# A shifted-window attention block in which two strips of neighbouring images become one unit of work

**Profile.** The page is one execution under the profiler, slowest core; times in us unless marked ns, Lnnn a source line. Parts: engine busy times, 40 slices in busy tenths (PEclk is TensorE's granted clock), DMA queues, the critical chain, the costliest instruction groups (busy, mean ns, idle before and its releaser), DMA issues.

```text
span 3334.6 us, 154729 instructions
## 1 busy us (share of the span) xinstructions
PE 3043.9 (91%) x60592; PEld 2116.8 (63%) x60592; DVE 2680.7 (80%) x7717; ACT 2350.4 (70%) x5123; POOL 1944.9 (58%) x2953
## 2 busy tenths in 40 slices
PE   3899999999999999999999999999999999999997
PEld 3566666666666666666666666666666666666665
DVE  4787888887888888888878888888888888888885
ACT  2677767776767776776777677777677767767774
POOL 1465566565656656665655665666565566556654
PEclk9999999999999999999999999999999999999999
DMA  2121221221222122121212212212222221222121
GB/s 46 16 28 25 28 28 25 28 28 25 26 28 27 25 27 28 25 28 25 28 25 28 28 25 28 28 25 28 27 26 26 27 28 24 28 26 27 25 28 17
DMA packets 848648, 89.20 MB, mean 27 GB/s; under 512 B 846704, under 2 KB 847536, under 8 KB 847984
## 3 DMA queue, kind: packets, MB, share of 16 engines
q1 hardware_dynamic: 843776, 77.23, 19.2%
q10 hardware_dynamic: 4208, 2.48, 0.3%
HBM read 41.01 MB, written 38.54 MB: 24 GB/s over the span
## 4 chain that ended last, share of the span: by engine, by line
PE 48%; DVE 24%; POOL 15%; issue 8%; ACT 4%; ACTq 1%; DVEq 0%; DMA 0%; POOLq 0%
PE ps L330 26%; PE ps L351 6%; PE ps L472 6%; POOL rstd L1061 6%; PE ps L494 5%; POOL logits L1111 5%; DVE stats L839 4%; DVE x L898 3%; POOL h_lo L1105 3%; DVE row_sum L938 3%; ACT expd L734 2%; DVE logits L926 2%; DVE x_a L966 2%; DVE row_max L933 2%; DVE v_lo_sb L917 2%
## 5 line engine op out<-in xcount | busy, mean ns | idle before, releaser
L727 ACT ACTIVATE gelu<-ps,bias 128x392 f32<-128x392 f32 x768 | 451.7, 588 | 673.7 <-PE ps L330 666.0
L1105 POOL TENSOR_TENSOR h_lo<-gelu,h_hi 128x392 f16<-128x392 f32 x384 | 356.8, 929 | 911.8 <-DVE h_hi L956 911.5
L1111 POOL TENSOR_TENSOR logits<-logits,row_max 128x392 f32<-128x392 f32 x384 | 318.0, 842 | 213.8 <-DVE row_max L933 213.8
L864 DVE TENSOR_TENSOR pt_lo_sb<-ps,pt_hi_sb 128x294 f16<-128x294 f32 x512 | 224.8, 460 | 234.8 <-ACT pt_hi_sb L661 230.9
L1118 POOL TENSOR_TENSOR probs<-expd,row_inv 128x392 f32<-128x392 f32 x384 | 318.5, 844 | 126.4 <-DVE row_inv L943 126.4
L1061 POOL TENSOR_TENSOR rstd<-var,power_sb 98x4 f32<-98x4 f32 x256 | 345.2, 1348 | 20.0
L740 ACT ACT_TABLE_LOAD x256 | 328.4, 1283 | 25.7 <-issue 21.3
L330 PE MATMUL ps<-x2a_hi,wa_hi 128*128 128x392 f16 x768 | 258.2, 336 | 78.0 <-DVE x L898 75.8
L839 DVE BATCH_NORM_STATS2 stats<-ps 98x6 f32<-98x192 f32 x1024 | 316.3, 349 | 12.9 <-PE ps L375 12.8
L956 DVE CAST h_hi<-gelu 128x392 f16<-128x392 f32 x768 | 262.7, 356 | 24.5 <-ACT gelu L727 19.4
L539 PE MATMUL ps<-h_hi,w_hi 128*128 128x392 f16 x768 | 251.9, 328 | 19.3 <-POOL h_lo L1105 14.8
(11 more groups left out here) (170 smaller groups left out, 10600.2 us busy)
## 6 DMA issues: line engine op xcount, KB each, us to landing
xa<-in_x SPq DMA_DIRECT2D x128, 106.0 KB
out_dram<-out_a SPq DMA_DIRECT2D x128, 106.0 KB
xa<-in_x SPq DMA_DIRECT2D x128, 79.5 KB
out_dram<-out_a SPq DMA_DIRECT2D x128, 79.5 KB
xb<-in_x SPq DMA_DIRECT2D x128, 28.0 KB
out_dram<-out_b SPq DMA_DIRECT2D x128, 28.0 KB
xb<-in_x SPq DMA_DIRECT2D x128, 25.0 KB
out_dram<-out_b SPq DMA_DIRECT2D x128, 25.0 KB
```

The lines of the kernel that those rows point to most:

```text
L727: act.activation(gelu[:, j, :], bank("f1", j)[:, 0:T], ACT.Gelu, bias=bias[:, BF1 + j:BF1 + j + 1], scale=1.0 / W_SCALE).then_inc(gelu_don ...
L1105: pool.tensor_tensor(h_lo[:, j, :], gelu[:, j, :], h_hi[:, j, :], ALU.subtract).then_inc(h_odd, 1)
L1111: pool.tensor_tensor(rows, rows, row_max[:, p, :].unsqueeze(2) .to_broadcast([128, NW, N]), ALU.subtract).then_inc(s_shifted, 1)
```

**Timings so far.**

| what | value |
| --- | --- |
| measured time, median of 3 | 3325.91 us |
| the profiled execution's own time | 3336.34 us |
| span of its trace | 3334.6 us |
| TensorE (PE) busy | 3043.9 us, 91% of the span, 60592 matmuls |
| VectorE (DVE) busy | 2680.7 us, 80%, 7717 instructions |
| ScalarE (ACT) busy | 2350.4 us, 70%, 5123 instructions |
| GpSimd (POOL) busy | 1944.9 us, 58%, 2953 instructions |
| chain of waits, share by engine | PE 48%, DVE 24%, POOL 15%, issue 8%, ACT 4% |
| main DMA queue | 843776 packets, 19.2% of the 16 engines' time |
| granted TensorE clock | 0.99 of full speed |

**Reference program.**

```python
B, C, H, W = x.shape                      # 16, 192, 56, 56
x = jnp.transpose(x, (0, 2, 3, 1))
shortcut = x
xn = _ln(x, norm1_g, norm1_b)
xs = jnp.roll(xn, (-SHIFT, -SHIFT), axis=(1, 2))          # SHIFT = 3
xw = xs.reshape(B, H // WS, WS, W // WS, WS, C).transpose(0, 1, 3, 2, 4, 5).reshape(-1, N, C)
qkv = (xw @ qkv_w.T + qkv_b).reshape(-1, N, 3, HEADS, HD) # N = 49, 6 heads of 32
q, k, v = (qkv[:, :, 0], qkv[:, :, 1], qkv[:, :, 2])
attn = jnp.einsum('bnhd,bmhd->bhnm', q * SCALE, k) + rpb[None]
attn = attn.reshape(B, nW, HEADS, N, N) + mask[None, :, None]
attn = jax.nn.softmax(attn.reshape(-1, HEADS, N, N), axis=-1)
out = jnp.einsum('bhnm,bmhd->bnhd', attn, v).reshape(-1, N, C)
out = out @ proj_w.T + proj_b
...
x = shortcut + out                                        # after the windows are put back
h = _ln(x, norm2_g, norm2_b)
h = jax.nn.gelu(h @ fc1_w.T + fc1_b, approximate=False)   # 192 -> 768
x = x + (h @ fc2_w.T + fc2_b)                             # 768 -> 192
```

**Patch.** Two strips that stand at the same height of two neighbouring images are now one unit, and there are 64 units. Channels 128 to 191 of the two images share one tile, image 0 on partitions 0 to 63 and image 1 on partitions 64 to 127, each with all 392 columns. The products with 64 output channels now have one matmul per image with 392 columns where they had one per half strip with 196 columns. Nearly every tile exists once per image of the pair. The lists of steps of all engines and the list of banks are written anew for the longer iteration; the distances of the stages stay 0 to 3 iterations, which are now iterations of a pair. The input tiles xa and xb, which were double by strip, hold one pair and are loaded again when it has been copied out. The kernel switches the activation table twice in an iteration, as before. In the lists of steps below (TensorE, the start of VectorE, GpSimd) only the lines of the new version are given, those with a blank in the first column are common to both.

```diff
-STRIPS = B * ROWS
-PLAIN = B * (ROWS - 1)
+PAIRS = B * ROWS // 2
+PLAIN = B * (ROWS - 1) // 2
...
-        xa = [sb(f"xa{i}", [CA, WS, W]) for i in range(2)]
-        xb = [sb(f"xb{i}", [128, WS, HALFW]) for i in range(2)]
-        xw_a = [sb(f"xw_a{i}", [CA, T]) for i in range(2)]
-        xw_b = [sb(f"xw_b{i}", [128, TH]) for i in range(2)]
-        stats1, mv1 = sb("stats1", [128, NPAIR, 6]), sb("mv1", [128, NPAIR, 2])
-        var1, rstd1, shift1 = sb("var1", [128, 4]), sb("rstd1", [128, 4]), sb("shift1", [128, 4])
-        xn_tok = sb("xn_tok", [128, 2, 2 * C])
-        xna_hi, xna_lo = sb("xna_hi", [CA, NPAIR, 2, NP], f16), sb("xna_lo", [CA, NPAIR, 2, NP], f16)
-        xn3 = sb("xn3", [128, NPAIR, 2, NP], f16)
-        q_hi, q_lo = sb("q_hi", [128, T], f16), sb("q_lo", [128, T], f16)
-        k_hi, k_lo = sb("k_hi", [128, T], f16), sb("k_lo", [128, T], f16)
-        q45_hi, q45_lo = sb("q45_hi", [128, TH], f16), sb("q45_lo", [128, TH], f16)
-        k45_hi, k45_lo = sb("k45_hi", [128, TH], f16), sb("k45_lo", [128, TH], f16)
-        v_hi, v_lo = sb("v_hi_sb", [128, NPAIR, C], f16), sb("v_lo_sb", [128, NPAIR, C], f16)
+        xa, xb = [sb(f"xa{i}", [CA, WS, W]) for i in range(2)], sb("xb", [128, WS, W])
+        xw_a = [[sb(f"xw_a{i}{j}", [CA, T]) for j in range(2)] for i in range(2)]
+        xw_b = [sb(f"xw_b{i}", [128, T]) for i in range(2)]
+        stats1, mv1 = sb("stats1", [128, 2 * NPAIR, 6]), sb("mv1", [128, 2 * NPAIR, 2])
...
-        ORDER = [("pt", 2, 2, 2), ("f1", 1, 7, 3), ("o", 0, 3, 2), ("o", 1, 4, 2), ("pt", 3, 0, 2),
-                 ("qk", 0, 1, 1), ("qk", 1, 2, 1), ("f1", 2, 5, 3), ("qk", 2, 7, 1),
-                 ("f1", 3, 1, 3), ("pj", 1, 2, 2), ("pj", 0, 0, 2), ("s", 0, 1, 1), ("s", 2, 3, 1),
-                 ("s", 1, 2, 1), ("t2", 0, 4, 2), ("t2", 1, 0, 2), ("f1", 4, 5, 3), ("t1", 0, 7, 0),
-                 ("f1", 5, 1, 3), ("t1", 1, 5, 0), ("f2", 0, 6, 3), ("v", 0, 4, 1), ("n2", 0, 0, 2),
-                 ("n2", 1, 1, 2), ("v", 1, 2, 1), ("f2", 1, 3, 3), ("f1", 0, 1, 2), ("nt", 0, 0, 0),
-                 ("nt", 1, 6, 0), ("pt", 0, 3, 1), ("pt", 1, 5, 1)]
+        TURN = ((0, 0), (0, 1), (0, 2), (1, 1), (1, 0), (1, 2))
+        ORDER = [("f", 0, 4, 3), ("f", 1, 7, 3), ("f", 2, 6, 3), ("nt", 0, 3, 1), ("nt", 1, 1, 1),
+                 ("f", 3, 5, 3), ("nt", 2, 0, 1), ("f", 4, 4, 3), ("pt", 0, 2, 2), ("pt", 1, 6, 2),
+                 ("f", 5, 5, 3), ("pt", 2, 7, 2), ("f", 6, 4, 3), ("f", 7, 3, 3), ("qk", 0, 0, 1),
+                 ("pt", 3, 5, 2), ("qk", 1, 4, 1), ("ql", 0, 6, 1), ("o", 0, 1, 2), ("o", 1, 2, 2),
+                 ("qk", 2, 7, 1), ("qk", 3, 0, 1), ("f", 8, 5, 3), ("f", 9, 3, 3), ("pt", 4, 4, 2),
+                 ("pt", 5, 6, 2), ("r", 0, 7, 3), ("o", 2, 4, 2), ("o", 3, 5, 2), ("pt", 6, 6, 2),
+                 ("v", 0, 0, 1), ("pt", 7, 7, 2), ("f", 10, 3, 3), ("v", 1, 1, 1), ("xt", 0, 3, 0),
+                 ("v", 2, 0, 1), ("xt", 1, 2, 0), ("f", 11, 6, 3), ("pj", 0, 1, 2), ("pj", 1, 4, 2),
+                 ("pj", 2, 5, 2), ("s", 0, 7, 1), ("s", 1, 0, 1), ("yt", 0, 1, 2), ("yt", 1, 5, 2),
+                 ("yt", 2, 6, 2), ("yt", 3, 7, 2), ("r", 1, 4, 3), ("ql", 1, 0, 1), ("r", 2, 4, 3),
+                 ("s", 2, 5, 1), ("s", 3, 0, 1), ("xt", 2, 3, 0), ("xt", 3, 1, 0), ("ny", 0, 7, 2),
+                 ("ny", 1, 4, 2), ("v", 3, 6, 1), ("ny", 2, 0, 2), ("s", 4, 2, 1), ("s", 5, 5, 1)]
...
-                for row, rows, at in ((WS * i + SHIFT, 4, 0),
-                                      (0 if last else WS * i + (SHIFT + 4), 3, 4)):
-                    r = slice(at, at + rows)
-                    im_a, im_b = (tensor[bass.ds(b, 1), c0:c1, bass.ds(row * W, rows * W)].rearrange(
-                        "b c (r w) -> (b c) r w", w=W) for c0, c1 in ((0, CA), (CA, C)))
-                    yield im_a[:, :, SHIFT:W], a[:, r, 0:CUT]
-                    yield im_a[:, :, 0:SHIFT], a[:, r, CUT:W]
-                    yield im_b[:, :, SHIFT:SHIFT + HALFW], b_[0:CB, r, :]
-                    yield im_b[:, :, SHIFT + HALFW:W], b_[CB:128, r, 0:HALFW - SHIFT]
-                    yield im_b[:, :, 0:SHIFT], b_[CB:128, r, HALFW - SHIFT:HALFW]
...
+            def moves(tensor, a, b_, s):
+                i, b = s // (B // 2), s % (B // 2) * 2
+                for par in range(2):
+                    for row, rows, at in ((WS * i + SHIFT, 4, 0),
+                                          (0 if i == ROWS - 1 else WS * i + (SHIFT + 4), 3, 4)):
+                        r = slice(at, at + rows)
+                        for c0, c1, tile in ((0, CA, a[par]), (CA, C, b_[side(par)])):
+                            image = tensor[b + par, c0:c1, row * W:(row + rows) * W].rearrange(
+                                "c (r w) -> c r w", w=W)
+                            yield image[:, :, SHIFT:W], tile[:, r, 0:CUT]
+                            yield image[:, :, 0:SHIFT], tile[:, r, CUT:W]
+            def load(s):
+                for image, tile in moves(x, xa, xb, s):
+                    sp.dma_start(tile, image).then_inc(x_loaded, 16)
+            def store(s):
+                for image, tile in moves(out, out_a, out_b, s):
+                    sp.dma_start(image, tile).then_inc(out_stored, 16)
+            load(0)
+            for s in range(PAIRS + 2):
+                if s + 1 < PAIRS:
+                    sp.wait_ge(xw_ready, 3 * s + 3)
+                    load(s + 1)
+                if s >= 2:
+                    sp.wait_ge(out_ready, 3 * (s - 2) + 3)
+                    store(s - 2)
+            sp.wait_ge(out_stored, PAIR_MOVES * PAIRS)
...
-                    for half in range(2):
-                        last = nc.tensor.matmul(dst[CB * half:CB * half + CB], w[:, cols], a[half],
+                    for par in range(2):
+                        last = nc.tensor.matmul(dst[side(par)], w[:, cols], a[par],
...
             def contract_b(m):
-                wait_bank("f2", 1, m)
+                wait_bank("r", 2, m)
+                alone(pe, passed_pe)
                 for j in range(HT):
                     cols = slice(C * j + CA, C * j + C)
                     for n, (w2, hh) in enumerate(((w2_hi, h_hi), (w2_hi, h_lo), (w2_lo, h_hi))):
-                        for half in range(2):
-                            last = nc.tensor.matmul(bank("f2", 1)[CB * half:CB * half + CB, 0:TH],
-                                                    w2[:, cols],
-                                                    hh[:, j, TH * half:TH * half + TH],
-                                                    start=j == 0 and n == 0,
+                        for par in range(2):
+                            last = nc.tensor.matmul(bank("r", 2)[side(par), 0:T], w2[:, cols],
+                                                    hh[par][:, j, :], start=j == 0 and n == 0,
                                                     stop=j == HT - 1 and n == 2)
...
+            def normed_lo_2(u, i):
+                dve.wait_ge(x2_hi, 4 * u + i + 2)
+                if i == 0:
+                    for par in range(2):
+                        dve.tensor_tensor(x23[par][side(1 - par), :], bank("ny", 0)[side(par), 0:T],
+                                          x23[par][side(par), :], ALU.subtract).then_inc(x2_lo, 1)
+                else:
+                    dve.tensor_tensor(x2a_lo[i - 1][:, :], bank("ny", i)[:, 0:T], x2a_hi[i - 1][:, :],
                                       ALU.subtract).then_inc(x2_lo, 1)
...
             def iteration(t, slot):
                 u, m, r = t - 1, t - 2, t - 3
                 if has(m):
+                    scores(m, 5)
+                if has(r):
+                    hidden(r, 0)
+                    hidden(r, 1)
+                    hidden(r, 2)
+                if has(u):
+                    to_channels_1(u, 0)
+                    to_channels_1(u, 1)
+                if has(r):
+                    hidden(r, 3)
+                if has(u):
+                    to_channels_1(u, 2)
+                if has(r):
+                    hidden(r, 4)
+                if has(m):
+                    turn_probs(m, 0)
+                    turn_probs(m, 1)
+                if has(r):
+                    hidden(r, 5)
+                if has(m):
                     turn_probs(m, 2)
                 if has(r):
+                    hidden(r, 6)
+                    hidden(r, 7)
+                if has(u):
+                    queries_keys(u, 0)
+                if has(m):
+                    turn_probs(m, 3)
+                if has(u):
+                    queries_keys(u, 1)
+                    queries_keys_45(u, 0)
                 if has(m):
                     attend(m, 0)
                     attend(m, 1)
+                if has(u):
+                    queries_keys(u, 2)
+                    queries_keys(u, 3)
+                if has(r):
+                    hidden(r, 8)
+                    hidden(r, 9)
                 if has(m):
                     attend(m, 2)
```

(280 more changed lines are left out.)

927 lines of the change are left out of this document (448 added, 479 removed).

**After the run.** New time over old: 1.2129, so slower.

The changed kernel takes 4034.38 us, the median of four runs (4025.08 to 4046.71), against 3325.44 us before: a ratio of 1.2129, 95% interval 1.209 to 1.2167. It is 21% slower, where 2.6% faster was forecast.

A forecast was written before the change was run, and what follows sets the result against it. TensorE was taken to set the pace: 3326 us, less 125 us of stalls, plus 35 us for longer fill and drain, gave about 3236 us; the prediction was 3240 us, range 3150 to 3370.

The forecast's parts named there:

- the strongest way to slower: Rival: single input buffer reloaded behind the previous store, plus new orders: 2 us more per pair, 128 us; about 3390 us; slower 0.19.
- The column-tiled products: On TensorE: wider products bring nearly nothing, as both halves already run side by side and the same columns stream.
- The saving in stalls: On TensorE: about half of some 3.7 us per strip of switches and stalls goes, about 1 us net, 125 us in all.
- The first and last iterations: Filling and draining: each such iteration is twice as long while the pipeline is partly empty, 35 us more.
- The work taken off ScalarE and VectorE: Merged 64-channel steps, half as many, save about 115 us of VectorE and about 100 us of ScalarE.
- table load: On ScalarE: 128 of the 256 activation table loads at 1283 ns go, 164 us.

**Why the prediction was wrong.**

**The main cause.** The changed kernel took 4034 us because SyncE's one list of DMAs closes a circle: the load of the next pair stands behind the stores of the pair that is finished in the same iteration, the single input buffer leaves no pair in reserve, and GpSimd's list puts the low parts of the MLP's hidden layer, which that finish waits for, behind the copy of the loaded pair. One turn costs 38.1 us of computing, from the copy of the loaded pair to the finish, 21.9 us of issuing 32 DMAs and 1.8 us until the last has landed, 61.8 us, while the engines alone need 47.9 us. With the store moved back one round in that list, and nothing else changed, the kernel took 3188.98 us, so the circle costs 845 us. With two input buffers and the list as it was it took 3203.67 us. The queue issued nothing for 41 us, while the input tiles were free for 33 of them. The Trainium skill ("DMA: Bandwidth & Descriptors", "Anatomy of one DMA — SWDGE (gpsimd) path"), in a section on transfers from GpSimd, has a sentence on the DMA engines in general that bears on it: they "do not wait on semaphores", and any such wait happens on the issuing sequencer before dispatch. It would follow that a wait for an output holds up every load written behind it, and the trace of SyncE's queue agrees.

**The step that failed** was the price of that circle. The prediction saw it, as the strongest way to slower: a single input buffer, reloaded behind the previous store in one queue. The sum for 3240 us had nothing for it and let TensorE set the pace; the rival that named it priced it, together with what the new lists of steps might hold up, at 2 us more per pair, 128 us in all, and slower had a chance of 0.19. It cost 13 to 14 us per pair (845 us over 64 pairs, or a period of 61.8 us against 47.9 us). The 2 us came from no row. The trace of the kernel before held the price; these are the first and the last row of one strip's 20 DMAs in the timeline of its SyncE queue:

```profile
1622.00 0.99 SPq L296 DMA_DIRECT2D out_dram<-out_a  x2
...
1636.08 2.73 SPq L292 DMA_DIRECT2D xb<-in_x  x3
```

Twenty issues from 1622.00 to 1638.81 are 0.84 us each, so 32 in a row would have been put at some 27 us. In the order of GpSimd's new list only nine instructions lie between the last finish and the next copy (subtractions, shortcuts, normalisations and one low part), and at the 0.84 to 0.93 us that each took before they make some 8 us of work; in the trace after they end 9.4 us behind the finish (1552.53 to 1561.92). An estimate from these figures leaves a wait of over 10 us per pair, 640 us or more, and could have been made from the diff and the rows of before.

**A unit twice as large makes the same buffer shallower.** Before, the two tiles xa held two successive units of work, each 10 loads, and the load of strip t+2 had a whole strip of slack: GpSimd waited 8.0 us for the input in the whole run. After, both tiles belong to one unit.

**The column-tiled products** were forecast to bring TensorE nearly nothing, since two matmuls of 196 columns already ran side by side, a pair every 0.08 us. That held. The 64-channel half of the second MLP product took 1.7 us for the 36 matmuls of one strip before (1616.51 to 1618.22 in its timeline), so 3.4 us for two; in the chain of the kernel after, the 36 matmuls of a pair take 3.19 us. The row, with start, length and count:

```profile
1534.11 3.19 PE ps L543 x36
```

**The saving in stalls** was right in direction and somewhat too small. It can be read where the circle is open, with the store moved back one round: 47.9 us per pair against 50.6 us, some 173 us over 64 pairs, where the sum had 125 us. The wait for the low part of x2 ahead of the first hidden product fell from 75.8 to 26.3 us in the run. But TensorE's idle time as a whole fell only from 291 to 278 us; most of the gain is in its busy time (3043.9 to 2905.5 us), that is in the distances between matmuls whose records overlap, and how much of it is stalls, and how much comes from the 7% fewer matmuls, was not taken apart. The first and last iterations cost more, as foreseen: span less 64 periods is about 96 us before and 118 us with the circle open, 22 us more where 35 were put. So the forecast of 3240 us was for a kernel that exists, but as the one with the store moved back (3189 us).

**The work taken off ScalarE and VectorE** was half right. The merged steps on channels 128 to 191, which had 196 columns, saved VectorE 110 us (484.6 us to 374.4 us over those steps) where 115 were put, and ScalarE 105 us (377 us to 272 us) where 100 were put. But nearly no table load went: 256 in the run after against 259 before. The prediction, and the text ahead of it, took the number of switches in an iteration to be two as before. The new list of ScalarE alternates between the exponentials and the GELU four times in an iteration, so half as many iterations load as often. And VectorE is busy for 2752.6 us, 72 us more than before, since the cast of the hidden layer grew from 356 to 486 ns and the subtraction beside it from 565 to 790 ns; the last section has what the trace shows of the cast.

**The clock** followed the idle time. The windows view of the kernel after, around one wait for the input (TensorE's matmuls are the first pair, the granted clock is the third number from the end):

```profile
1572.00:1577.50 5.50, 0.00 (x0) 0.00 (x0) 0.00 (x0) 0.00 (x0) 1.29 (x2) 0.50 0.27 34
1577.50:1581.00 3.50, 3.23 (x83) 2.29 (x84) 2.05 (x4) 0.41 (x1) 2.62 (x5) 0.50 0.00 0
...
1584.00:1587.00 3.00, 3.00 (x94) 2.58 (x73) 2.23 (x5) 2.08 (x4) 0.00 (x0) 1.00 0.00 0
```

TensorE had been idle for 12.43 us; the granted clock was 0.50 (its level of 1.2 GHz) by then, stayed there while it worked again until 1581, was 0.90 on the mean of the next 3 us, and 1.00 (2.4 GHz) from 1584. At the lower level the 192-column matmuls start 0.16 us apart, at the upper 0.08 us. That is a cost of the wait, and one that does not show in the period: less the wait for input it is 47.9 us with this dip in the turn, and 47.9 us in the kernel without a wait. With the circle open the mean clock is 0.992, against 0.895.

**What to carry to other kernels.**

Before units of work are merged, walk each in-order DMA queue for one iteration: if a load stands behind a store that waits for this iteration's result, the load's tile has no second buffer, and that result in turn waits for something that stands behind the use of the load in an engine's list, the period is at least the computing from that use to the result, plus every issue, plus the landing. Price that sum from the timeline of the queue, issue by issue: 20 issues in a strip (16.8 us) cost nothing that shows beside the path, and 32 in a pair cost 21.9 us on it. The cure can be an order alone: with the load first and the store one round later, this kernel took 3188.98 us in place of 4034.38 us.

**What the runs showed of the hardware that was not expected.**

In the changed kernel and those made from it, issuing one strided DMA takes SyncE's queue about 0.65 us, whatever its size. These stores of 39.8 and 106 KB are from the changed kernel with the narrow stores left out; a wide and a narrow one together take 1.14 to 1.31 us in most rows of the kernel after.

```profile
1574.61 0.62 SPq L317 DMA_DIRECT2D out_dram<-out_b  x1
1575.27 0.60 SPq L317 DMA_DIRECT2D out_dram<-out_a  x1
```

Leaving out eight stores of 2.2 to 6.0 KB each, 5% of the stored bytes, shortened the kernel by 4.5 us per pair while the circle was closed (4034.38 to 3742.84 us), and by nothing that shows with the store moved back one round (3188.98 and 3189.64 us). The Trainium skill ("DMA: Bandwidth & Descriptors", "Rules for kernel authors") says that spreading DMAs over other issuing engines doesn't help the bandwidth and "only saves sequencer issue time"; here that time was what counted. Whether a second queue would have helped was not tried.

The same cast on VectorE takes 0.36 us or 0.87 us. These rows are of the kernel after, VectorE and GpSimd in the same 8 us:

```profile
1548.30 0.36 DVE L1045 CAST h_hi<-gelu 128x392 f16<-128x392 f32 x1
...
1551.89 0.87 DVE L1045 CAST h_hi<-gelu 128x392 f16<-128x392 f32 x1
...
1554.91 0.35 DVE L1045 CAST h_hi<-gelu 128x392 f16<-128x392 f32 x1
```

```profile
1550.90 0.84 POOL L1256 TENSOR_TENSOR out_a<-x_a,b_fc_sb 128x392 f32<-128x392 f32 x1
1551.69 0.84 POOL L1256 TENSOR_TENSOR out_b<-x_b,b_fc_sb 128x392 f32<-128x392 f32 x1
...
1554.90 1.06 POOL L1270 TENSOR_TENSOR logits<-logits,row_max 128x392 f32<-128x392 f32 x1
```

The first quick one ran while GpSimd was idle (1547.4 to 1549.2). The slow one began at 1551.89 inside a GpSimd addition that ended at 1552.53, and ended itself 0.23 us after that. The last cast began together with a GpSimd subtraction and was quick; here the subtraction was the slow one, 1.06 us where 0.84 us is usual. It is so throughout 750 us of this trace (1200 to 1950 us): 84 casts that began while GpSimd was idle took 0.35 to 0.37 us; 48 that began inside a GpSimd instruction took 0.52 to 0.93 us, and every one of them ended 0.21 to 0.23 us after that instruction; 12 that began within 0.02 us of one took 0.35 us, and the GpSimd instruction 1.06 or 1.07 us.

The Trainium skill ("SBUF — State Buffer", "SBUF: two separate sides") calls the port pair that the two engines share an "exclusive lock": whichever starts first has it for its whole instruction, and the other waits. The trace agrees, but for one thing: a held-up cast ends 0.21 to 0.23 us after the recorded end of the GpSimd instruction, not 0.35 us after it. More casts come to lie beside GpSimd's work in the new lists (the mean cast grew from 356 to 486 ns); no run changed that alone.
